# An early-fusion block on one core: beta broadcast from three bf16 parts, VectorE's scan without a loop, first key and value rows loaded at another place

## The diff under test

Beta of each group is split on VectorE into three bf16 parts that sum to it (`split_beta`, run one group late), stored with one DMA per group in `parts_dram`. In the scan the three parts of a batch of 8 steps are loaded into 96 partitions of `KB`, and `spread_beta` is one bf16 matmul over those 96 rows with a 0/1 matrix `pick`. The compact float32 copy of beta for GpSimd keeps only the half that GpSimd reads. VectorE's loop over scan bodies becomes straight code. The first batch's key rows and value rows are loaded after the first two groups instead of at the end of the stage.

```diff
+            def store_parts(sp, n, u):
+                sp.wait_ge(parts_ready, n + 2)
+                sp.dma_start(parts_d[ds(n * TG, TG)].rearrange("(j tp) b q f -> (tp b) j (q f)", tp=2),
+                             parts[:, u].rearrange("p j q f -> p j (q f)")).then_inc(parts_stored[u], 16)
...
-                sp.dma_start(beta_d[:, ds(n * TG, TG)].rearrange("q t s f -> q (t s) f"),
-                             kvb_d[:, ds(n * TG, TG), :, BO:BO + P].rearrange("q t s f -> q (t s) f")).then_inc(
-                                 compacted, 16)
+                sp.dma_start(beta_d[:, ds(n * TG, TG)].rearrange("g t s f -> g (t s) f"),
+                             kvb_d[:, ds(n * TG, TG), :, BO:BO + P].rearrange("(g a) t s f -> a g (t s) f", a=2)[1]
+                             ).then_inc(compacted, 16)
...
+                    store(sp, 0, 0)
+                    store_columns(sp, 0, 0)
+                    stores(0)
                     sp.wait_ge(zero_filled, 16)
                     load_key_rows(sp, 0, 0, range(4))
                     load_value_rows(sp, 0, 0)
+                    with sp.Fori(1, NG // 2 - 1) as i:
+                        stores(i)
+                    store_parts(sp, NG - 2, 0)
...
+                    def split_beta(n, u, value):
+                        dve.wait_ge(patch_h, IG)
+                        dve.wait_ge(opb_ready, n + 1 + PRIMED)
+                        dve.wait_ge(parts_stored[u], value)
+                        beta = opb[:, u, :, BO:BO + P]
+                        nc.vector.tensor_copy(parts[:, u, :, 0], beta).then_inc(parts_step, 1)
+                        dve.wait_ge(parts_step, n * 3 + 5)
+                        nc.vector.tensor_tensor(beta_in[:], beta, parts[:, u, :, 0], ALU.subtract).then_inc(parts_step, 1)
+                        dve.wait_ge(parts_step, n * 3 + 6)
+                        nc.vector.tensor_copy(parts[:, u, :, 1], beta_in[:]).then_inc(parts_step, 1)
+                        dve.wait_ge(parts_step, n * 3 + 7)
+                        nc.vector.tensor_tensor(parts[:, u, :, 2], beta_in[:], parts[:, u, :, 1],
+                                                ALU.subtract).then_inc(parts_ready, 1)
...
                         if again:
                             stage_rows(n + XS, u)
                             clear_slot(u)
+                        before = 1 - u % 2
+                        split_beta(n - 1, before,
+                                   n * (PARTS_STORES // 2) + (PARTS_AHEAD + PRIMED - (1 + before) * (PARTS_STORES // 2)))
...
+                    def load_beta_parts(b, v):
+                        for q in range(3):
+                            sp.dma_start(
+                                KB[TG * NB * q:TG * NB * q + TG * NB, v].rearrange("p (s f) -> p s f", f=P),
+                                parts_d[ds(b * TG, TG), :, q, :].rearrange("t (g s) f -> (t g) s f", g=NB)[
+                                    :, 0:SLOTS // 2, :]).then_inc(ops_in[v], 16)
...
-                        nc.tensor.matmul(BETA, spread_b[X], KV[:, r // TG, r % TG].rearrange("p x f -> p (x f)"),
+                        nc.tensor.matmul(BETA, pick_step[0:PART_ROWS, r % TG], KB[0:PART_ROWS, r // TG, X * UNIT:X * UNIT + UNIT],
                                          start=True, stop=True).then_inc(beta_ps, 1)
...
-                    with dve.Fori(0, BODIES - 1) as i:
-                        body(i, False)
-                    body(BODIES - 1, True)
+                    for i in range(BODIES):
+                        body(i, i == BODIES - 1)
```

More of the change, by code:

```diff
@@ L27 @@
 U32 = mybir.dt.uint32
+BF16 = mybir.dt.bfloat16
 ds = bass.ds
@@ L31 @@
 PRIMED = 1
+PARTS_AHEAD = 16
 def early_fusion_kernel(nc, patches, wtok, idx, embs, wtxt, w_in, w_proj, b_beta, w_out,
-                        gate_w, w_down, w_up, up_b, down_b, iota8, consts, out):
+                        gate_w, w_down, w_up, up_b, down_b, iota8, consts, pick, out):
     IG, _, FK, GT = patches.shape
@@ L66, in early_fusion_kernel @@
     kvb_d = nc.dram_tensor("kvb_dram", [UA, T, SLOTS // 2, 3 * P], F32).ap()
-    beta_d = nc.dram_tensor("beta_dram", [UA, T, SLOTS // 2, P], F32).ap()
+    parts_d = nc.dram_tensor("parts_dram", [T, B, 3, P], BF16).ap()
+    beta_d = nc.dram_tensor("beta_dram", [NB, T, SLOTS // 2, P], F32).ap()
     keyT_d = nc.dram_tensor("keyT_dram", [NB, NB, NS, T, SLOTS], F32).ap()
@@ L91, in early_fusion_kernel @@
             "p2_read_act", "kn_ready", "kqT_read", "tanh_ready", "xt_ps", "xt_read", "sum_ready", "z_ready",
-            "opb_stored0", "opb_stored1", "kqT_stored0", "kqT_stored1", "sq_out0", "sq_out1")}
+            "opb_stored0", "opb_stored1", "parts_stored0", "parts_stored1", "kqT_stored0", "kqT_stored1", "sq_out0", "sq_out1")}
         with nc.Block() as block:
@@ L97, in _ @@
                     sp.sem_inc(s, PRIMED)
+                for u in range(2):
+                    sp.sem_inc(primed[f"parts_stored{u}"], PARTS_AHEAD)
         turns_dve, turns_pool = sem("turns_dve"), sem("turns_pool")
@@ L116, in early_fusion_kernel @@
         scan = whole.enter_context(ExitStack())
-        consts_sb, consts_in = sb(scan, "consts_sb", [P, 5, P]), sem("consts_in")
-        spread_v, spread_b, mask = consts_sb[:, 0, :], [consts_sb[:, 1 + X, :] for X in range(2)], consts_sb[:, 3, :]
-        by_place = consts_sb[:, 4, :]
+        consts_sb, consts_in = sb(scan, "consts_sb", [P, 3, P]), sem("consts_in")
+        spread_v, mask, by_place = (consts_sb[:, k, :] for k in range(3))
         KV = sb(scan, "KV", [P, 2, TG, XM, P])
@@ L127, in key_columns @@
             return held[:, at:at + 31 * KT_COL + 1:KT_COL]
+        parts_stored = [primed[f"parts_stored{u}"] for u in range(2)]
         kv_clear, kt_clear, zero_filled = sem("kv_clear"), sem("kt_clear"), sem("zero_filled")
         ops_in = [sem(f"ops_in{v}") for v in range(2)]
-        OPS_PER_BATCH = 16 * 28
+        OPS_PER_BATCH = 16 * 29
+        PART_ROWS = TG * 3 * NB
         def load_key_columns(sp, b, v):
@@ L152, in load_value_rows @@
                              ).then_inc(ops_in[v], 16)
[L153 to L156, removed]
         with ExitStack() as ctx:
@@ L178, in early_fusion_kernel @@
             beta_in = sb(ctx, "beta_in", [P, NT, P])
+            parts = wtok_sb[:].rearrange("p k d -> p (k d)").bitcast(BF16).rearrange(
+                "p (u j q f) -> p u j q f", u=2, j=NT, q=3)
             ksq = sb(ctx, "ksq", [P, NT, P])
@@ L215, in early_fusion_kernel @@
             compacted = sem("compacted")
+            parts_step, parts_ready = sem("parts_step"), sem("parts_ready")
+            PARTS_STORES = 16
             ksq_ready, kss_ready, beta_in_ready = sem("ksq_ready"), primed["kss_ready"], sem("beta_in_ready")
@@ L256, in _, with stores @@
                     sp.dma_start(consts_sb[:], consts).then_inc(consts_in, 16)
-                    store(sp, 0, 0)
-                    store_columns(sp, 0, 0)
-                    with sp.Fori(0, NG // 2 - 1) as i:
+                    def stores(i):
                         for u in range(2):
@@ L263, in _ @@
                             compact(sp, i * 2 + u, u)
+                            store_parts(sp, i * 2 + u, u)
+                    store(sp, 0, 0)
+                    store_columns(sp, 0, 0)
+                    stores(0)
                     sp.wait_ge(zero_filled, 16)
@@ L384, in group @@
                         dve.wait_ge(opb_ready, n + PRIMED)
+                        dve.wait_ge(parts_ready, n + 1)
                         nc.vector.tensor_tensor(
@@ L397, in group @@
                             knorm[:].unsqueeze(3).to_broadcast([P, NT, NB, NS]), ALU.mult, ALU.mult).then_inc(kn_ready, 1)
+                    nc.vector.memset(opb[:, 1, :, BO:BO + P], 0.0).then_inc(parts_step, 1)
+                    dve.wait_ge(parts_step, 1)
                     norm_stats(0)
@@ L405, in _ @@
                         group(n, n % XS, n < TG_TXT, False, n == NG - 1)
+                    split_beta(NG - 1, 1, (NG - 2) * (PARTS_STORES // 2) + PARTS_AHEAD + PRIMED)
                 @block.scalar
@@ L582, in _ @@
                     compact(sp, NG - 1, 1)
+                    store_parts(sp, NG - 1, 1)
                     sp.dma_start(wout_sb[:], w_out).then_inc(wout_in, 16)
@@ L665, in early_fusion_kernel @@
                                                        [primed[f"sq_out{q}"] for q in range(2)])
-            zero16, zero16_ready = sb(scan, "zero16", [P, UNIT], mybir.dt.bfloat16), sem("zero16_ready")
+            KB = sb(scan, "KB", [P, 2, SLOTS // 2 * P], BF16)
+            pick_sb, pick_in = sb(scan, "pick_sb", [P, TG * P // 2], I32), sem("pick_in")
+            pick_step = pick_sb[:].bitcast(BF16).rearrange("p (t f) -> p t f", t=TG)
+            zero16, zero16_ready = sb(scan, "zero16", [P, UNIT], BF16), sem("zero16_ready")
             arg_open = [sem(f"arg_open{a}") for a in range(2)]
@@ L701, in load_brep @@
                         brep[NS * g:NS * g + NS, q],
```

(23 more changed lines are left out.)

## The program it belongs to

```python
def step(S, inp):                      # S: (64 sequences, 4 blocks, 32, 32); 144 time steps, one after the other
    logits_t, k_t, v_t, beta_t, q_t = inp
    ...                                # uw: weights of the two chosen blocks; kn: k_t over its norm
    retrieved = jnp.einsum('bnij,bnj->bni', S, kn)
    delta = v_t - retrieved
    outer = delta[..., :, None] * kn[..., None, :]
    S_upd = jnp.tanh(beta_t[..., None] * S + outer)
    S_new = (1.0 - w) * S + w * S_upd  # w: uw of the block
    Sq = jnp.einsum('bnij,bj->bni', S_new, q_t)
    ...
beta = jax.nn.sigmoid((xf @ W_beta.T).reshape(Tt, batch, nb, n) + b_beta)
```

## Where the time went without the edit

| | |
|---|---|
| median of 3 runs | 1785.73 us (1784.93 to 1787.21) |
| the profiled execution's own time | 1788.02 us |
| its span in the trace | 1786.3 us |
| mean granted TensorE clock, share of full | 0.969 |
| TensorE matmul busy | 1608.3 us (90%) |
| VectorE busy | 1384.0 us (77%) |
| GpSimd busy | 1169.7 us (65%) |
| ScalarE busy | 836.5 us (47%) |
| stretch 800 to 1100 us (scan): PE, DVE, POOL, ACT busy | 288.60, 274.43, 250.03, 136.40 us |
| stretch 120 to 180 us (first stage): PE, DVE busy | 59.52, 35.18 us |

### Its profile

One profiled execution on the slowest core, in us unless ns is written; L12 is line 12 of the kernel. 1 busy time (PEld: TensorE's weight loads), 2 busy tenths in 40 slices (PEclk: granted clock), 3 DMA queues, 4 the chain that ended last, 5 costly groups with the idle time before them and its releaser, 6 DMA issues. The chain is left out here.

```text
span 1786.3 us, 41272 instructions
## 1 busy us (share of the span) xinstructions
PE 1608.3 (90%) x13412; PEld 1073.4 (60%) x13557; DVE 1384.0 (77%) x2188; ACT 836.5 (47%) x1490; POOL 1169.7 (65%) x835
## 2 busy tenths in 40 slices
PE   7999999739999999999999999999999998697774
PEld 5666666426666666666666666666666665465773
DVE  3565655249999999999999999999999997576654
ACT  1555555414444444444444444444444444465666
POOL 6444440027888888888888888888888886662430
PEclk9999999869999999999999999999999998898997
DMA  3232322255545545655555465565546542430008
GB/s 127 60 82 80 87 74 87 77 119 109 88 110 112 97 105 107 120 93 112 115 94 102 101 120 98 110 114 105 104 100 113 97 100 61 129 96 12 1 1 212
DMA packets 176542, 171.14 MB, mean 96 GB/s; under 512 B 61557, under 2 KB 160368, under 8 KB 166788
## 3 DMA queue, kind: packets, MB, share of 16 engines
q1 hardware_dynamic: 168340, 165.77, 42.6%
q0 software_dynamic: 5120, 1.05, 0.7%
q10 hardware_dynamic: 2928, 2.25, 0.6%
HBM read 139.81 MB, written 44.02 MB: 103 GB/s over the span
## 5 line engine op out<-in xcount | busy, mean ns | idle before, releaser
L793 POOL TENSOR_TENSOR keep<-S,route 128x1024 f32<-128x1024 f32 x288 | 566.6, 1967 | 0.0
L790 POOL TENSOR_TENSOR decayed<-S,brep 128x512 f32<-128x512 f32 x288 | 374.7, 1301 | 215.1 <-DVE S L953 188.8
L884 PEld LDWEIGHTS ps<-delta,KV 16*128 16x128 f32 x4608 | 302.0, 185 | 263.3 <-issue 187.9
L818 ACT ACTIVATE ps<-ps 128x512 f32<-128x512 f32 x288 | 167.6, 582 | 577.9 <-PE ps L884 577.9
L884 PE MATMUL ps<-delta,KV 16*128 16x128 f32 x4608 | 411.9, 296 | 24.5 <-ACT ps L814 5.1
L953 DVE TENSOR_TENSOR S<-ps,keep 128x1024 f32<-128x1024 f32 x288 | 352.7, 1225 | 27.4 <-DVE ps L947 1.9
L947 DVE TENSOR_TENSOR ps<-ps,route 128x1024 f32<-128x1024 f32 x288 | 355.0, 1233 | 10.1
L868 PE MATMUL ps<-KV,consts_sb 128*128 128x512 f32 x576 | 296.0, 596 | 9.6 <-DVE zero L977 9.6
L937 DVE TENSOR_TENSOR ps<-ps,S 128x512 f32<-128x512 f32 x288 | 202.4, 703 | 55.7 <-DVE S L953 49.9
L292 POOL DMA_INDIRECT xcat<-emb_dram,rel_g x128 | 127.8, 998 | 122.0 <-DVE xcat L318 82.4
L814 ACT ACTIVATE ps<-decayed 128x512 f32<-128x512 f32 x288 | 173.3, 602 | 66.2 <-POOL decayed L790 31.6
(11 more groups left out here) (175 smaller groups left out, 1674.6 us busy)
## 6 DMA issues: line engine op xcount, KB each, us to landing
brep<-beta_dram SPq DMA_DIRECT2D x280, 256.0 KB, 5.0
kvb_dram<-opb SPq DMA_DIRECT2D x144, 96.0 KB
route<-route_dram SPq DMA_DIRECT2D x72, 128.0 KB, 2.9
out_dram<-held SPq DMA_DIRECT2D x36, 256.0 KB, 3.1
keyT_dram<-kT SPq DMA_DIRECT2D x18, 256.0 KB, 2.4
beta_dram<-kvb_dram SPq DMA_DIRECT2D x18, 256.0 KB
KV<-kvb_dram SPq DMA_DIRECT2D x288, 16.0 KB
KV<-kvb_dram SPq DMA_DIRECT2D x36, 128.0 KB
```

The source lines that it names most:

```text
L790: nc.gpsimd.tensor_tensor(decayed[:, X], S[:, at(1, X)], brep[:, (r // 2) % 2, r % 2, X * UNIT:(X + 1) * UNIT], ALU.mult).then_inc(decayed ...
L793: nc.gpsimd.tensor_tensor(grouped(keep[:, of_half(X)]), grouped(S[:, of_half(X)]), weight(r, 1, X), ALU.mult).then_inc(keep_ready, 1)
L818: nc.scalar.activation(NEW[1][X], ARG[1][X], ACT.Tanh).then_inc(tanh_ready, 1)
L884: mm = nc.tensor.matmul(ARG[a][X][:, u * P:(u + 1) * P], KV[32 * c:32 * c + 16, r // TG, r % TG, 2 * X + m, :], delta[32 * c:32 * c + 16, ...
```

## Timing with the edit

The kernel now needs 2.6% less time.

The changed kernel took 1741.54 us (median of 4 runs, 1736.71 to 1742.8) against 1786.28 us for the kernel before on the same chip: ratio 0.9744, 95% interval 0.9725 to 0.9763. That is 44.7 us less; 20 were forecast.

The account below looks back on a forecast made before the run. The prediction took a four-engine loop in the scan's 288 half-steps of 3.87 us as the bound, with VectorE limiting the gain. 1785.7 - 20 = 1766 us, other terms counted as about nothing; range 1754 to 1785 us.

Parts of the forecast that it names:

- The chain, the idle piece in it and the direction: Scan half-step: one loop over four engines; outer product waits 0.54 us for TensorE's spread and clearing; faster by over 0.2%: 0.78.
- TensorE's saving: Scan: beta spread as one bf16 matmul (382 ns) replaces two 592 ns passes, about 0.8 us less TensorE time per half-step.
- The scaling on VectorE can start 0.05 to 0.10 us sooner; VectorE is then full: Scan: scaling follows the residual directly, VectorE allows no more; 288 x 0.07 = 20 us saved, at most 29 us.
- The unrolled scan: VectorE's scan written as straight code instead of a loop: saves 0 to 2 us.
- The lower clock as the way to a slower kernel: Scan: idler TensorE gets the lower clock; a tenth of half-steps 2 us longer adds 58 us, 1824 us; slower: 0.10.
- The first stage counted as 0: First stage: four added VectorE passes per group, at most 3.4 us, fit in 3.9 us of VectorE idle time; cost 0.
- The start of the scan counted as even: End of first stage: early key and value rows save SyncE about 1 us; extra stores and loads give it back.

## Review

### Why the prediction was wrong

**What made the kernel faster: TensorE's time in each half-step.** The spread of beta as one bf16 matmul holds TensorE 0.22 us (1004.46 to 1004.68, start to start) where the float32 one held it 0.86 us (1006.48 to 1007.34). TensorE then takes up the outer product 0.15 us after its seed has ended and no longer 0.54, the tanh ends earlier, and the half-step falls from 3.87 to 3.69 us. The kernel before, with the new state (L953) at both ends, the retrieval (L855), the spread (L868) and the clearing (L872):

```profile
1003.88 1.23 DVE L953 TENSOR_TENSOR S<-ps,keep 128x1024 f32<-128x1024 f32 x1
...
1005.20 0.69 PE L855 MATMUL ps<-S,held 128*32 128x128 f32 x16
...
1006.48 1.02 PE L868 MATMUL ps<-KV,consts_sb 128*128 128x512 f32 x2
...
1007.34 0.38 PE L872 MATMUL ps<-zero 128*128 128x512 bf16 x1
...
1007.75 1.23 DVE L953 TENSOR_TENSOR S<-ps,keep 128x1024 f32<-128x1024 f32 x1
```

With the bf16 spread issued four times, so that TensorE was held as long as before, and all the rest of the change kept, the kernel took 1787.35 us against 1785.51 for the kernel before and 1741.54 for the change as it is. With the bf16 spread kept and VectorE's scan put back into a loop whose code stands 43 instructions later, the kernel took 1741.29 us. So TensorE's time is the main cause, needed for the whole gain, and the written-out scan is not needed for it.

**The chain, the idle piece in it and the direction: right.** The prediction found the 0.54 us that the outer product, its seed ready, waited for TensorE's spread and clearing, and that the second tanh and VectorE nearly tied. TensorE's saving was given as 0.8 us, priced from the durations in the rows; start to start it was 0.64 us. Nothing hung on that: both are more than the 0.54 us of the wait.

**The step that failed: "The scaling on VectorE can start 0.05 to 0.10 us sooner; VectorE is then full".** The term was mis-sized: 0.07 us in 288 half-steps, 20 us and at most 29. The half-step lost 0.18 us. From the traces: the scaling starts 0.34 us after the residual's start instead of 0.47 (0.13 us), the residual 2.03 us after the new state's start instead of 2.07 (0.04 us), and the new state 1.32 us after the scaling's start instead of 1.33 (0.01 us). By its 0.10 us at most, the prediction let the scaling start at most 0.05 us before the end of the residual ahead of it (1006.42 - 0.10, against 1006.37). In the kernel after, the scaling starts 0.08 us before the residual's end (1004.27 against 1003.93 + 0.42 = 1004.35). A start time close to the end of the operation ahead says little when another wait ends at the same moment; it has to be taken from a place where nothing else is waited for.

Nor is VectorE quite full: it still stands idle for 0.07 us ahead of the residual (1003.93, the decay having ended at 1003.86). The residual waits for TensorE's retrieval, which starts 1.28 us after the new state's start (1003.18) and before did so after 1.32 us (1005.20), close behind the outer product. The new half-step is the sum of that 1.28 us, 0.75 us from the retrieval's start to the residual's, 0.34 us to the scaling's and 1.32 us to the new state's. The decay is not in this chain: with VectorE's loop put back it started 0.16 us later after the new state, and the median half-step stayed at 3.69 us.

By the new length 287 half-steps would have given 52 us; 43.3 came. The mean half-step is 3.73 us, not 3.69: nine half-steps of 4.0 to 5.7 us, at the start, around 495 to 510 and 725 to 740 us and at the end, add 8.3 us, where three long ones added 2.5 us before.

**The unrolled scan, "0 to 2 us": the size was right.** Alone in the kernel before it gave nothing, 1785.06 us against 1785.51. In the kernel after, putting the loop back cost 32 us (1773.94 us), but with the same loop standing 43 or 86 instructions later the kernel took 1741.29 and 1738.57 us, no more than the straight code. So the loop itself costs nothing that can be measured; one place of its code in memory does. At that place VectorE stood up to 3.8 us at the turns (22.4 us in 7 stalls), the instruction queue made 93 fetches instead of 58, and TensorE's granted clock fell to its lower level after the turns. The Trainium skill, "Runtime: NRT & Kernel Launch", section "Instruction fetch mechanics", says that a taken branch whose target is not among the code pages held forces a fetch before the engine can go on. The runs agree in kind: the same loop stalled or did not, by the place of its code, and fetched more where it stalled. Straight code has no such turn.

**The lower clock as the way to a slower kernel: it came, and small.** The prediction had named this as its way to 1824 us: TensorE, with more idle time, is granted the lower clock in a part of the scan. With TensorE busy 268 of 300 us in place of 289, the granted clock was at its upper level from 744 us to the end of the steady scan. After the scan's start it fell for two short stretches before that, of 6.8 us each, where the half-steps of 5.44 us at 501 and 733 us lie. One of them, and the upper level after it, in rows of windows of the kernel after (us, busy us and instructions of PE, PEld, DVE, ACT, POOL, then clock, DMA share, GB/s):

```profile
722.00:742.00 20.00, 18.52 (x179) 11.53 (x177) 16.52 (x20) 8.33 (x16) 15.46 (x11) 0.83 0.73 133
744.00:1400.00 656.00, 585.68 (x6567) 377.40 (x6568) 618.70 (x711) 309.74 (x555) 570.27 (x355) 1.00 0.58 113
```

The outer product at 733 us took 2.52 us instead of 1.49. The price was 5.2 us for both with the late new states ahead of them, where 58 us had been named. Before either fall VectorE's new state came 0.44 us late (at 497.37 and 729.47 us, "issue"; no run tells why), and TensorE idled 0.46 us ahead of the retrieval after the second. VectorE's wait in the kernel after, 480 to 1400 us:

```profile
DVE S L1008 <- issue: 0.9, 2, 0.4
```

The same in the kernel with four spreads, and its clock, at the upper level throughout:

```profile
DVE S L1010 <- DVE ps L1004: 0.9, 2, 0.4
```

```profile
480.00:1400.00 920.00, 903.54 (x9488) 566.26 (x9488) 847.67 (x949) 414.10 (x741) 765.98 (x475) 1.00 0.55 107
```

There the new state came late twice as well (at 502.35 us by the same 0.44 us), but TensorE was busy for 98% of the time and the clock did not fall. So the fall came with the idle time that the change gave TensorE, as the prediction had feared, but not by that alone: with the loop 86 instructions later TensorE was as idle (919.61 us busy of 1030, 430 to 1460 us), one half-step took 4.02 us, and the clock stayed up. The Trainium skill, "TensorE: Matmul & The Clock Gate", section "HAM oscillation — how this bites in real kernels", has it that waits between bursts of matmuls throttle TensorE again and that this is paid at each. The loop that stalled at its turns shows it, with the retrieval at 1.10 us in place of 0.69 after a stall.

**The first stage counted as 0: right.** From 120 to 180 us TensorE was busy 59.52 us in both kernels, VectorE 42.72 us instead of 35.18. The four passes of VectorE took 2.2 us of the 3.9 us that were idle per group.

**The start of the scan counted as even: right, but by luck in the sizes.** The prediction set about 1 us of shorter work of SyncE against as much for the extra stores and loads; both were about 4 us. The stage with the groups ended about 4 us earlier (the router's first operation at 356.76 us, not 360.92), the scan's first loads were issued 5.7 us earlier (374.27, not 379.97). But the first GpSimd operation came at 391.34 us, not 390.69: the block then waited for its loads. The first spread, which needs beta's parts, started at 387.45 us, 12 us after the last load of them was issued; the route weights landed 11.0 to 13.5 us after their issue (median 12.8, against 5.8 before). Everything won ahead of the scan was given back there. The early loads were not run by themselves.

**Not explained:** the stages after the scan took 271.8 us instead of 274.9. The variants of the kernel after (loop put back, moved, four spreads) show 270.3 to 272.4 us too, and the kernel before with straight code 275.2 us; no run tells why.

### What to carry to other kernels

When a chain goes through four engines and one of them works off something else while the next link is ready, time taken from that something else counts until the next tie, even if another engine looks 91% busy; find what that engine can do back to back from a stretch where nothing holds it. Before crediting or blaming a loop, move its code: 43 instructions of padding moved this kernel by 32 us. And prove what a change gained by giving the suspected resource its load back with everything else kept.

### What the runs showed of the hardware that was not expected

A VectorE loop of 16 steps stalled 22.4 us in 7 turns at one place in the program and not at all 43 or 86 instructions later; each stall was followed by low-clock matmuls, and the kernel took 32 us more in all.

In the loop the decay started 0.19 us after the end of the new state that it waits for, and 0.03 us after it both in straight code and, in the loop, with that wait written last. Neither changed the time. That a wait whose count changes with the loop takes an instruction of its own ahead of the decay would explain it, but the traces do not show that instruction.

The same late start of a new state (0.44 us) was followed by a low granted clock where TensorE was 89% busy (66.98 of 75 us ahead of it), and not where it was 98% busy.

A bf16 matmul of 512 columns shows 0.38 us in the trace, but the next one starts 0.22 us after it; four in a row took 1.03 us. Its duration overstates what it takes from TensorE.
